# Rebuilding the output projection stage behind the attention: four buffers of heads, sums in place, the bias on GpSimd, the normalisation on ScalarE

**Profile.** The page is one execution under the profiler, slowest core; times in us unless marked ns, Lnnn a source line. Parts: engine busy times, 40 slices in busy tenths (PEclk is TensorE's granted clock), DMA queues, the critical chain, the costliest instruction groups (busy, mean ns, idle before and its releaser), DMA issues. The chain is left out here.

```text
span 2165.5 us, 31711 instructions
## 1 busy us (share of the span) xinstructions
PE 1963.4 (91%) x11732; PEld 1135.6 (52%) x11732; DVE 1476.9 (68%) x2071; ACT 1195.7 (55%) x2299; POOL 272.1 (13%) x298
## 2 busy tenths in 40 slices
PE   6878999999999968879778799999999998699999
PEld 5753333333333356668667433333333334588888
DVE  4677888888888154456456888888888861754444
ACT  3315777777777722244323077777777775333332
POOL 1020000000000003612361200000000000033222
PEclk9877999999999978989889699999999999899999
DMA  5684564453533041153366743535353503000001
GB/s 206 252 218 66 71 151 66 60 68 57 72 53 45 23 127 32 59 194 94 102 248 222 182 64 57 71 55 73 53 75 50 83 4 74 15 15 30 19 12 39
DMA packets 109082, 187.08 MB, mean 86 GB/s; under 512 B 30018, under 2 KB 75754, under 8 KB 108804
## 3 DMA queue, kind: packets, MB, share of 16 engines
q1 hardware_dynamic: 103668, 168.15, 36.6%
q0 software_dynamic: 5264, 16.91, 2.3%
HBM read 114.41 MB, written 70.07 MB: 85 GB/s over the span
## 5 line engine op out<-in xcount | busy, mean ns | idle before, releaser
L927 ACT ACTIVATE a_prob<-a_score 128x512 f32<-128x512 f32 (+1 forms) x1664 | 870.4, 601 | 249.8 <-PE a_score L852 249.3
L955 DVE TENSOR_REDUCE a_part_max<-a_run 128x2 f32<-128x1024 f32 x768 | 906.8, 1221 | 146.8 <-PE a_run L783 146.7
L852 PE MATMUL a_score<-a_qst,a_kst 50*128 50x512 f32 (+1 forms) x1664 | 611.7, 453 | 7.4 <-ACT a_prob L927 3.4
L852 PEld LDWEIGHTS a_score<-a_qst,a_kst 50*128 50x128 f32 (+1 forms) x1664 | 269.3, 183 | 512.5 <-ACT a_prob L927 482.0
L783 PE MATMUL a_run<-a_kst,a_qst 48*128 48x512 f32 (+1 forms) x2048 | 508.3, 416 | 30.4 <-DVE a_part_max L955 22.1
L827 PE MATMUL a_o_ps<-a_prob,a_va 128*17 128x512 f32 (+1 forms) x3328 | 441.8, 603 | 3.0 <-ACT a_prob L927 0.9
L783 PEld LDWEIGHTS a_run<-a_kst,a_qst 48*128 48x128 f32 x2048 | 245.3, 194 | 105.7 <-DVE a_part_max L955 68.3
L720 POOL TENSOR_TENSOR a_max_cols<-a_neg_max,a_zero 128x16 fp32r<-128x16 f32 x32 | 7.1, 222 | 1073.8 <-DVE a_neg_max L965 1073.8
L1847 DVE TENSOR_TENSOR golden_hidden<-golden_sg,golden_ups 128x512 f32<-128x512 f32 x64 | 43.9, 688 | 125.9 <-PE golden_ups L146 84.7
L1798 ACT ACTIVATE golden_sg<-golden_gps 128x512 f32<-128x512 f32 x64 | 38.3, 598 | 147.7 <-PE golden_gps L146 147.6
L827 PEld LDWEIGHTS a_o_ps<-a_prob,a_va 128*17 128x17 f32 (+1 forms) x3328 | 56.0, 95 | 107.9 <-ACT a_prob L927 57.1
(11 more groups left out here) (251 smaller groups left out, 1957.8 us busy)
## 6 DMA issues: line engine op xcount, KB each, us to landing
a_kst<-kparts SPq DMA_DIRECT2D x192, 200.1 KB, 7.2
kparts<-p_parts SPq DMA_DIRECT2D x32, 800.5 KB, 8.9
vals<-p_vst SPq DMA_DIRECT2D x8, 1768.0 KB, 6.0
a_va<-vals SPq DMA_DIRECT2D x32, 442.0 KB, 11.1
a_qst<-qparts SPq DMA_DIRECT2D x192, 64.0 KB, 7.7
cx<-in_ctx SPq DMA_DIRECT2D x6, 1536.0 KB
qparts<-p_parts SPq DMA_DIRECT2D x32, 256.0 KB, 5.6
sorted_in<-so_nothing POOLq DMA_DIRECT2D x1, 5120.0 KB, 18.1
```

Source lines behind the costliest of these rows:

```text
L852: nc.tensor.matmul(bank[0:kn, :], kst[r][at, j // DUO, k0:k0 + kn], qst[r][at, j // DUO, :], start=True, stop=True).then_inc(s_ready, 1)
L927: nc.scalar.activation(prob[(t % 2 if t < KT - 1 else 2) * G + j][0:kn, :], score_bank(u, t * G + j, ahead)[0:kn, :], ACT.Exp, scale=SCALE ...
L955: ins = nc.vector.reduce_max(part_max[r][:, at:at + DUO, a], run[n % NRS][:], AX_X)
```

**Old kernel.**

| what | value |
|---|---|
| profiled execution, its time | 2167.28 us |
| its span | 2165.5 us, granted TensorE clock 0.949 of full speed |
| busy | PE 1963.4 us (91%), DVE 1476.9 (68%), ACT 1195.7 (55%), POOL 272.1 (13%) |
| output projection stage, layer 0 | first transpose at 763.16, next stage's first matmul at 807.86 |
| output projection stage, layer 1 | first transpose at 1825.24, next stage's first ScalarE cast at 1867.09 |
| ScalarE, 128x256 copy out of PSUM | 0.37 us mean |
| ScalarE, 128x512 copy of the stage | 0.59 us mean |
| VectorE, `xres` copied back, 128x1024 | 0.69 us mean, 8 times |
| VectorE, bias added, 128x1024 | 1.22 us mean, 4 times |
| GpSimd, float32 add-like operation on 128x512 (in the experts) | 1.30 us mean |

**Computes.**

```python
x = x + xattn0(layernorm(x), ctx)          # ... ends in  out @ Wo.T
x = x + ffn0(layernorm(x))                 # 8 experts, top 2, and a shared expert
x = x + xattn1(layernorm(x), ctx)          # ... ends in  out @ Wo + bo
x = x + ffn1(layernorm(x))                 # 8 experts, all of them weighted ("golden")
def _layernorm(x, eps=1e-05):
    m, v = mean(x), var(x)
    return (x - m) / sqrt(v + eps)
```

**Change tried.**

- `Heads` has four buffers, one for each batch. Batches 0 to 2 are loaded while the attention's last unit runs; batch 3 is the first load of the stage, ahead of the next stage's weights.
- In layer 1 GpSimd adds the bias to the whole of `xres` in the attention block, behind its last other work. VectorE's bias addition is gone.
- The projection is added to `xres` in place; the buffers `xs` and the copy back are gone.
- The normalisation moves from VectorE (four tensor_scalar per batch) to ScalarE (four activations, with scale 1/sd and bias -mean/sd).
- The order of work changes: heads are turned two batches ahead, and VectorE does the statistics of batch b, then the low part of b-1, then the scales of b.
- The eight buffers `moved` of the shared expert's stage are now lent from the heads' buffers.
- In the attention the clearing of the outputs' bank moves behind the first unit's maxima.

```diff
             def __init__(self, st, l):
-                self.hd = [sb(st, f"m{l}_hd{k}", [P, TT, D]) for k in range(2)]
+                self.hd = [sb(st, f"m{l}_hd{b}", [P, TT, D]) for b in range(B)]
...
+                        if l:
+                            bias = bo_bc[:].rearrange("p (o n) -> p o n", o=1).to_broadcast([P, NT, D])
+                            nc.gpsimd.tensor_tensor(xres[:], xres[:], bias, ALU.add)
...
-                                    sp.wait_ge(att_out[r], 16 * (len(range(r, 2 * NG, RING)) + 1))
-                                for k in range(2):
-                                    merged.load(sp, k, k)
+                                    sp.wait_ge(att_out[r], 16 * (len(range(r, (B - 1) * NG, RING)) + 1))
+                                for b in range(B - 1):
+                                    merged.load(sp, b)
...
-                        nc.vector.memset(o_ps[:], 0.0).then_inc(o_free, 1)
...
                         for n in range(MAXES):
                             maximum(0, 0, n)
+                        nc.vector.memset(o_ps[:], 0.0).then_inc(o_free, 1)
...
                     def _(sp):
+                        merged.load(sp, B - 1)
                         ahead(sp)
-                        for i in range(0, B // 2 - 1):
-                            for k in range(2):
-                                sp.wait_ge(h_ready, (2 * i + k + 1) * C)
-                                merged.load(sp, k, 2 * i + 2 + k)
...
-                        run(pe, project_heads, turn)
+                        for b in range(2):
+                            turn_heads(b)
+                        for b in range(B):
+                            project_heads(b)
+                            if b + 2 < B:
+                                turn_heads(b + 2)
+                            if b:
+                                turn(b - 1)
+                        turn(B - 1)
...
+                        def spread(b):
+
+                            xt = tokens(b)
                             for h2 in range(2):
                                 dve.wait_ge(o_ready, b * 2 + h2 + 1)
-                                nc.vector.tensor_tensor(pair(xs[k], h2), pair(xs[k] if l else xt, h2), ops[h2][:], ALU.add
-                                                        ).then_inc(o_done, 1)
+                                half = xt[:, 2 * h2:2 * h2 + 2, :]
+                                nc.vector.tensor_tensor(half, half, ops[h2][:], ALU.add).then_inc(o_done, 1)
                             dve.wait_ge(o_done, b * 2 + 4)
-                            norms = Steps(dve, norm, b * NORM)
-                            layer_norm(dve, norms, lambda t: xs[k][:, t, :], normed(b, k), stats, mom, sd, var_ready, sd_ready, b)
-                            step.mark(nc.vector.tensor_copy(xt, xs[k][:]))
+                            for t in range(TT):
+                                steps.mark(nc.vector.bn_stats(stats[:, t, :], xt[:, t, :]))
...
+                        def scales(b):
+
+                            own = sd[b % 2]
+                            dve.wait_ge(sd_ready, b + 1)
+                            if b >= 2:
+                                dve.wait_ge(norm_done, (b - 1) * TT)
+                            steps.link(nc.vector.reciprocal(own[:, 3], own[:, 2]))
+                            nc.vector.tensor_tensor(own[:, 4], mom[:, 3], own[:, 3], ALU.mult).then_inc(scale_ready, 1)
...
-                        run(dve, normalize, low)
+                        for b in range(B):
+                            spread(b)
+                            if b:
+                                low(b - 1)
+                            scales(b)
+                        low(B - 1)
...
+                        def normalize(b):
+
+                            act.wait_ge(scale_ready, b + 1)
+                            if b >= 2:
+                                act.wait_ge(t_ready, (b - 1) * C)
+                            for t in range(TT):
+                                nc.scalar.activation(normed(b)[:, t, :], tokens(b)[:, t, :], ACT.Identity, scale=sd[b % 2][:, 3, t:t + 1],
+                                                     bias=sd[b % 2][:, 4, t:t + 1]).then_inc(norm_done, 1)
...
+                        copy_heads(0)
+                        copy_heads(1)
+                        for b in range(B):
+                            root(b)
+                            normalize(b)
+                            if b + 2 < B:
+                                copy_heads(b + 2)
+                            high(b)
...
-                moved = [sb(st, n_(f"moved{k}"), [P, D]) for k in range(len(sorting.scattered))] if sorting else None
+                moved = [lent[k // TT][:, k % TT, :] for k in range(len(sorting.scattered))] if sorting else None
```

More of the change, by code:

```diff
@@ L248, in __init__, with load @@
             def __init__(self, st, l):
-                self.hd = [sb(st, f"m{l}_hd{k}", [P, TT, D]) for k in range(2)]
-                self.loaded, self.l = [sem(f"m{l}_loaded{k}") for k in range(2)], l
-            def load(self, sp, k, b):
+                self.hd = [sb(st, f"m{l}_hd{b}", [P, TT, D]) for b in range(B)]
+                self.loaded, self.l = [sem(f"m{l}_loaded{b}") for b in range(B)], l
+            def load(self, sp, b):
                 for g in range(NG):
                     src = one(heads[self.l], b * NG + g).rearrange("o p (t n) -> p (o t) n", t=TT)
-                    sp.dma_start(self.hd[k][:, :, g * GD:(g + 1) * GD], src).then_inc(self.loaded[k], 16)
+                    sp.dma_start(self.hd[b][:, :, g * GD:(g + 1) * GD], src).then_inc(self.loaded[b], 16)
         def project(l, first):
@@ L1145, in merge_heads, with tokens, normed @@
                 xn_own = [sb(st, n_(f"xn{k}"), [P, TT, D]) for k in range(2)] if xn_kept is None else None
[L1146 to L1150, removed]
+                stats, mom = sb(st, n_("stats"), [P, TT, 6]), sb(st, n_("mom"), [P, 5, TT])
+                sd = [sb(st, n_(f"sd{k}"), [P, 5, TT]) for k in range(2)]
+                def tokens(b):
+                    return xres[:, b * TT:(b + 1) * TT, :]
+                def normed(b):
+                    return xn_own[b % 2] if xn_kept is None else xn_kept[:, b * TT:(b + 1) * TT, :]
                 hps = [ps(st, n_(f"hps{k}"), [P, BANK]) for k in range(C)]
@@ L1155, in merge_heads @@
                 h_ready, h_done, o_ready, o_done = sem(n_("h_ready")), sem(n_("h_done")), sem(n_("o_ready")), sem(n_("o_done"))
-                rstep, norm, var_ready, sd_ready = sem(n_("rstep")), sem(n_("norm")), sem(n_("var_ready")), sem(n_("sd_ready"))
+                vstep, var_ready, sd_ready = sem(n_("vstep")), sem(n_("var_ready")), sem(n_("sd_ready"))
+                scale_ready, norm_done = sem(n_("scale_ready")), sem(n_("norm_done"))
                 t_ready, t_high, t_done = sem(n_("t_ready")), sem(n_("t_high")), sem(n_("t_done"))
-                def run(eng, begin, end):
-                    for k in range(2):
-                        begin(k, k)
-                    for i in range(0, B // 2 - 1):
[L1164 to L1168, removed]
                 with nc.Block() as block:
@@ L1172, in _, with turn_heads @@
                     def _(sp):
+                        merged.load(sp, B - 1)
                         ahead(sp)
-                        for i in range(0, B // 2 - 1):
-                            for k in range(2):
-                                sp.wait_ge(h_ready, (2 * i + k + 1) * C)
-                                merged.load(sp, k, 2 * i + 2 + k)
                     @block.tensor
                     def _(pe):
-                        def project_heads(b, k):
-                            pe.wait_ge(loaded[k], (b - k + 2) * (NG * 16 // 2))
+                        def turn_heads(b):
+                            pe.wait_ge(loaded[b], NG * 16)
                             for c in range(C):
@@ L1186, in project_heads @@
                                     last = nc.tensor.transpose(hps[c][:, t * P:(t + 1) * P],
-                                                               hd[k][:, t, c * P:(c + 1) * P], ident[:])
+                                                               hd[b][:, t, c * P:(c + 1) * P], ident[:])
                                 last.then_inc(h_ready, 1)
+                        def project_heads(b):
                             pe.wait_ge(h_done, (b + 2) * C)
@@ L1193, in project_heads @@
                                 for c in range(C):
-                                    last = nc.tensor.matmul(ops[t // 2][:, t % 2, :], hdT[k][:, c, t * P:(t + 1) * P],
+                                    last = nc.tensor.matmul(ops[t // 2][:, t % 2, :], hdT[b % 2][:, c, t * P:(t + 1) * P],
                                                             w[:, c, :], start=(c == 0), stop=(c == C - 1))
@@ L1197, in project_heads, with turn @@
                                     last.then_inc(o_ready, 1)
```

(55 more changed lines are left out.)

**Estimate beforehand.** VectorE was taken to set layer 1's pace, late heads to delay layer 0. Savings of 7 (layer 1), 10 (layer 0) and 0.5 us (clearing), 17.5 off 2175, gave 2157.5, predicted as 2157 us, range 2144 to 2171.

**Effect.** The edit saved 0.62% of the run time.

The changed kernel takes 2158.71 us (median of 20 runs, 2152.85 to 2176.82), the kernel before in its 20 runs 2173.49 us (2162.69 to 2187.67). The ratio is 0.9938, with a 95% interval of 0.9916 to 0.9959: 0.62% faster, 13.5 us of 2173.49, between 8.9 and 18.3; the two medians lie 14.8 us apart. The forecast was 2157 us (2144 to 2171).

The account below looks back on a forecast made before the run.

Parts of the forecast that it names:

- The late heads, layer 0: Output projection stage, layer 0: TensorE's 5.26 us wait for batch 2's heads and slow transposes go; whole layer saves 10 us.
- VectorE as the pace of layer 1: Output projection stage, layer 1: VectorE's filled 8.45 us per batch sets the pace; layer 1 saves 7 us.
- The normalising operations as a gain: Output projection stage: taking four normalising operations off VectorE counts 1.38 of the 3.3 us removed per batch.
- The fill and the drain: Output projection stage: period near 6 us, fill and drain about 15 us, so the stage lasts 34 to 35 us.
- ScalarE's term: Output projection stage: four activations at about 0.4 us beside 2.2 us of copies; ScalarE stays below VectorE and TensorE.
- The clearing: Head of the attention's first maxima: 0.48 us clearing moves to where VectorE waits anyway, saving 0.5 us over both layers.
- The bias on GpSimd: Last attention unit: GpSimd's bias over 4096 columns takes some 10 us, free because GpSimd has nothing else there.
- The risk of table loads: ScalarE in the stage: sixteen table fetches of 1.28 us, 20 us, and late copies give back all, ending at 2178 us.

**Why the prediction was right in its time, and where its terms were off.**

The forecast was 2157 us (2144 to 2171) and "within 1%"; the measured median is 2158.71, 0.62% below the kernel before. The cause is the output projection stage, which fell from 44.22 to 35.45 us in layer 0 and from 40.91 to 35.49 in layer 1, and a stage that is a block of its own gives its saving to the whole. Two things made it: in layer 0 the heads that were loaded ahead (6.8 us), and in both layers two operations taken off VectorE, the copy back and layer 1's bias addition (1.8 us in layer 0, 5.6 in layer 1). Moving the normalisation and the new order of work gave nothing.

That the time was met so closely has some luck in it. The forecast took 17.5 us off 2175, a median of 3 runs; the median of 20 is 2173.49, and the saving was 14.8 us by the medians and 13.5 by the ratio. A base 1.5 us too high hid part of a saving put 3 to 4 us too high.

The kernels from the old to the new, each row with one more change than the row above, in us for layer 0 and layer 1. The first column of times runs from the end of the first projection to the end of the stage, so that the clock's rise at the head is left out. It holds three periods from one batch's statistics to the next, 0.8 us ahead of them, and the drain from the last statistics on:

| kernel | from the first projection's end | three periods | drain |
|---|---|---|---|
| before | 35.49, 32.44 | 27.53, 24.16 | 7.20, 7.53 |
| heads loaded ahead | 28.67, 32.45 | 20.37, 24.16 | 7.53, 7.53 |
| and copy back and bias off VectorE | 26.88, 26.89 | 18.59, 18.59 | 7.53, 7.53 |
| and the new order of work | 26.97, 26.97 | 17.85, 17.85 | 8.37, 8.36 |
| and the normalisation on ScalarE: the changed kernel | 27.01, 27.00 | 16.99, 17.00 | 9.26, 9.25 |
| the changed kernel, ScalarE copying the heads first | 25.85, 25.85 | 15.84, 15.83 | 9.25, 9.26 |

- **The late heads, layer 0: right.** The forecast took the heads' DMA wait and the slow transposes behind it as layer 0's extra cost, and 10 us as its whole saving; measured are 8.8. With only the loads moved ahead, layer 0's stage fell from 44.22 to 36.61 us, of which 0.79 are an earlier clock, and layer 1's did not move by more than its own 0.51 us of clock. So the loads are the larger part of layer 0's gain and no part of layer 1's. The forecast named the slow transposes behind the wait (1.97 us for 1.04) and left out the slow projection behind them, 6.25 us for 3.72 at a granted clock of 0.50, which went with the wait too.
- **VectorE as the pace of layer 1: right, and the main cause there.** With the bias and the copy back taken off VectorE on top of the loads, order and normalisation left alone, the period fell from 8.45 to 6.6 us and layer 1's stage from 40.40 to 35.01 us; that is all of its gain. In layer 0, which has only the copy back to lose, 36.61 became 34.97. VectorE was not filled quite as evenly as the forecast had it: the first of layer 1's three periods was 7.26 us, and each held 0.27 us of waiting for the root.
- **The normalising operations as a gain: wrong.** The forecast counted their 1.38 us among 3.3 taken off VectorE per batch. With them put back on VectorE in the changed kernel, the stages were 34.77 and 35.37 us against 35.45 and 35.49, and from the first projection's end 26.97 in both against 27.01 and 27.00: moving them to ScalarE gained nothing. What the move took from the three periods (0.85 us) came back in the drain (0.89 us), where the last batch passes the slower normalisation alone. The new order did the same, 0.74 us off the periods and 0.83 onto the drain, since VectorE does the low part of one batch ahead of the scales of the next. The move can pay where ScalarE's list allows it: with the copies of the heads ahead of the normalisation the stages take 1.12 us less than with the normalisation on VectorE (where the copies first were not run).
- **The fill and the drain: mis-sized.** The forecast had a period near 6 us and about 15 us for fill and drain together; three such periods and 15 are 33, not its 34 to 35. Measured are 5.67 us a period, 9.2 to the first statistics and 9.3 from the last: 18.5 us. The drain alone grew by 1.7 us in layer 1, 0.75 of it the root's result waiting for VectorE's low part and 0.7 the longer normalisation.
- **ScalarE's term: mis-sized, and its order overlooked.** The forecast put an activation of 128x256 at about 0.4 us, near the 0.37 of a copy out of PSUM without operands per partition. It takes 586 ns, and four take 2.07 us, where VectorE took 1.38. "ScalarE stays below both" is true of its load, but its list puts the copies of the next heads behind the normalisation, so TensorE stood for 2.1 us. With the copies first the stages came to 33.8 and 32.9 us, 1.15 us of it in each stage by this order and the rest by the clock at the head. The forecast's savings of 7 and 10 us were 5.4 and 8.8, and 1.15 us of each shortfall is this order. The Trainium skill, ScalarE: Activation LUTs, section What ACT_TABLE_LOAD costs, has an activation with immediates at 186 ns + 0.833 ns a column, 93 ns more for each operand of one value per partition, and an overlap of 93 ns between neighbours; by that estimate ours takes 186 + 213 + 186 = 585 ns and four take 2.06 us. This trace agrees: 586 ns and 2.07 us.
- **The clearing: wrong by its 0.5 us.** In layer 0 the first maximum began 0.84 us behind the first product with the clearing in front of it and 0.83 us without; in layer 1, where the clocks differed, no gain shows. The 0.48 us had been hidden behind that product; the forecast had read the operation's duration and not the wait that ended last.
- **The bias on GpSimd: right.** It took 8.91 us where some 10 were forecast and ended 41.9 us before the stage; the stretch of the attention in which it ran lasted 35.46 us with it and without it. With the bias put back on VectorE in the changed kernel layer 1's stage grew by 2.78 us from its first projection's end. Two of its three periods grew by 1.1 us each, nearly the 1.22 of the operation, and the third, in which the clock fell, by 0.56.
- **The risk of table loads: did not come.** ScalarE loads one table of 1283 ns in each layer's stage, as before, and the root and the affine activation share it. The Trainium skill, ScalarE: Activation LUTs, section Table sets: the hidden batching unit, says that cheap functions stand in every set; the trace agrees for this pair.

The terms that were too large (1.6 us in layer 1, 1.2 in layer 0, 0.5 for the clearing) all point one way: the forecast of 17.5 us is 3.3 more than the 14.2 that the two stages gave. Of these 14.2, 0.3 are an earlier clock at the head of layer 0's stage.

**What to carry to other kernels.**

Taking work off the engine that sets the pace pays, and here the first two operations did all of it; the third moved to an engine that takes longer for it, and its gain was nil. With only four batches the drain counts as much as the period: price a change in both, since 0.85 us off three periods and 0.89 onto the drain are nothing. When an operation moves to another in-order engine, look at what stands behind it in that engine's list: here the copies of the next heads stood there, and putting them first was worth 1.15 us a stage. Cost a moved operation from a row with the same operands, not only the same shape.

**What the runs showed of the hardware that was not expected.**

Most units of the attention are equal to within 0.1 us, 35.67 from one copy of the outputs to the next, but single ones take 40.7. In the profile of the changed kernel there is one such unit in each layer; that of layer 1 lasts from 1528.32 to 1569.05. Its windows (columns: stretch, length, busy us and instructions of PE, PEld, DVE, ACT and POOL, granted clock, DMA share, GB/s):

```profile
1525.00:1530.00 5.00, 4.92 (x32) 1.75 (x29) 4.63 (x5) 4.21 (x9) 0.00 (x0) 0.92 0.36 64
1530.00:1535.00 5.00, 5.00 (x24) 2.78 (x18) 2.75 (x5) 2.07 (x4) 0.00 (x0) 0.50 1.04 129
1535.00:1540.00 5.00, 5.00 (x25) 1.74 (x24) 2.09 (x3) 2.69 (x5) 0.00 (x0) 0.50 1.04 129
1540.00:1545.00 5.00, 5.00 (x31) 2.26 (x23) 3.06 (x4) 2.58 (x5) 0.00 (x0) 0.72 0.59 122
1545.00:1550.00 5.00, 5.00 (x34) 1.98 (x32) 4.52 (x5) 3.94 (x9) 0.00 (x0) 1.00 0.00 0
```

TensorE, busy for 4.92 of the 5 us before, fell from full clock (1.00, 2.4 GHz) to 0.50 (1.2 GHz) for more than 10 us, fully busy all the while, and came back; the unit is 5.06 us longer than its neighbours. How many units are hit differs from run to run, in code that the change does not touch: in the kernel with the loads alone the attention of layer 0 took 635.3 us (units of 39.31, 37.39 and 42.30 among them), in the kernel before 623.1, and the kernel with the bias back had long units in both layers and a mean clock of 0.935. So the loads alone, whose stages are 8.1 us shorter, took 2171.36 us as a whole. The DMA traffic that stands beside this fall is not what the falls share. In the kernel that copies the heads first the clock fell in the same way almost without traffic:

```profile
684.00:689.00 5.00, 4.93 (x36) 2.00 (x32) 4.62 (x5) 4.01 (x10) 0.00 (x0) 0.99 0.01 2
689.00:694.00 5.00, 5.00 (x26) 2.50 (x18) 2.77 (x3) 2.76 (x6) 0.00 (x0) 0.50 0.00 0
694.00:699.00 5.00, 5.00 (x22) 2.03 (x25) 2.06 (x5) 2.21 (x5) 0.00 (x0) 0.50 0.09 28
```

What triggers the fall was not tried and stays open.

The clock also rises earlier or later at the head of the stage: its first projection took 6.12, 5.85 or 5.34 us in the old order of work and 4.90, 4.21 or 3.62 in the new one, where it begins about 1 us later, with the same instructions. So whole stages compare no closer than about half a microsecond. From that projection's end on, the two layers of one kernel agree to 0.01 us wherever they do the same work and the clock stays up.
